# The experts' second layer with the weights' two parts side by side, as 512 columns

**Trace summary.** The page is one execution under the profiler, slowest core; times in us unless marked ns, Lnnn a source line. Parts: engine busy times, 40 slices in busy tenths (PEclk is TensorE's granted clock), DMA queues, the critical chain, the costliest instruction groups (busy, mean ns, idle before and its releaser), DMA issues. The chain is left out here.

```text
span 1937.9 us, 34014 instructions
## 1 busy us (share of the span) xinstructions
PE 1616.8 (83%) x9896; PEld 1358.5 (70%) x9896; DVE 995.0 (51%) x2459; ACT 663.5 (34%) x1395; POOL 480.1 (25%) x812
## 2 busy tenths in 40 slices
PE   5899999999999647999998059999729999999990
PEld 4788888888888635778777035555617888888880
DVE  5455555555555464555553632323385556566543
ACT  2323333333333202223222523333204454554554
POOL 0021121121111004555554000000013454544530
PEclk9999999999999757999999579999559999999995
DMA  4033433433432551111111824333751111111118
GB/s 152 8 112 137 154 116 132 149 126 116 146 145 81 191 234 33 46 50 50 49 49 43 282 90 138 122 131 120 292 227 31 35 38 35 36 36 37 36 32 284
DMA packets 84823, 209.45 MB, mean 108 GB/s; under 512 B 8880, under 2 KB 66225, under 8 KB 80561
## 3 DMA queue, kind: packets, MB, share of 16 engines
q1 hardware_dynamic: 68176, 154.95, 23.0%
q0 software_dynamic: 11328, 30.95, 5.1%
q10 hardware_dynamic: 5280, 23.09, 3.0%
HBM read 150.89 MB, written 58.07 MB: 108 GB/s over the span
## 5 line engine op out<-in xcount | busy, mean ns | idle before, releaser
L1062 PE MATMUL bank<-ffn_w_in_parts,ffn_x_t 128*128 128x512 f32 x1416 | 363.6, 404 | 18.9 <-DVE ffn_w_in_parts L1189 18.8
L1062 PEld LDWEIGHTS bank<-ffn_w_in_parts,ffn_x_t 128*128 128x128 f32 x1416 | 259.4, 191 | 78.6 <-DVE ffn_w_in_parts L1189 28.1
L1086 PE MATMUL bank<-ffn_w_out_parts,ffn_hidden_t 128*128 128x256 f32 x2124 | 286.0, 289 | 25.8 <-DVE ffn_hidden_t L1178 25.7
L1086 PEld LDWEIGHTS bank<-ffn_w_out_parts,ffn_hidden_t 128*128 128x128 f32 x2124 | 264.5, 193 | 30.3 <-issue 20.0
L502 PE MATMUL bank<-h_t,attn_h_tile 128*128 128x512 f32 (+1 forms) x1092 | 250.7, 385 | 10.5 <-POOL attn_h_tile L399 6.8
L537 PE MATMUL bank<-support,attn_probs_t 128*128 128x512 f32 x650 | 245.4, 411 | 1.1 <-DVE attn_probs_t L429 1.1
L502 PEld LDWEIGHTS bank<-h_t,attn_h_tile 128*128 128x128 f32 x1092 | 199.3, 192 | 51.9 <-POOL attn_identity L389 7.0
L417 ACT CAST attn_probs_t<-bank 128x512 fp32r<-128x512 f32 (+1 forms) x182 | 98.8, 558 | 350.0 <-PE bank L511 350.0
L1128 ACT ACTIVATE ffn_silu_or_gelu<-bank,w_b_in 128x128 f32<-128x128 f32 x472 | 134.2, 367 | 190.6 <-PE bank L1073 190.6
L429 DVE TENSOR_TENSOR attn_probs_t<-bank,attn_probs_t 128x512 fp32r<-128x512 f32 (+1 forms) x182 | 116.5, 652 | 161.4 <-ACT attn_probs_t L417 161.4
L539 PE MATMUL bank<-support,attn_probs_t 128*128 128x256 f32 x676 | 185.6, 281 | 0.0
(11 more groups left out here) (233 smaller groups left out, 2221.9 us busy)
## 6 DMA issues: line engine op xcount, KB each, us to landing
adj_tile<-in_adj SPq DMA_DIRECT2D x25, 1663.5 KB, 8.5
mask<-attn_mask ACTq DMA_DIRECT2D x26, 832.0 KB, 3.4
nbr_mask<-mask SPq DMA_DIRECT2D x26, 832.0 KB, 4.4
comb_y<-y SPq DMA_DIRECT2D x12, 768.0 KB, 10.4
w_w_in<-in_w SPq DMA_DIRECT2D x2, 4096.0 KB, 17.7
w_w_in<-in_w_t SPq DMA_DIRECT2D x2, 4096.0 KB, 17.4
x_normed<-x SPq DMA_DIRECT2D x6, 768.0 KB, 7.1
xn<-x_normed SPq DMA_DIRECT2D x6, 768.0 KB, 35.3
```

The source lines that it names most:

```text
L1062: ins = pe.matmul(bank[2 + 2 * slot + b][:, :], XT[:, slot, xp, k, :], WIP[:, wp, k, b * CH:(b + 1) * CH], start=n == 0 and k == 0, stop=n ...
L1086: ins = pe.matmul(bank[7][:, 0:D], HTT[:, hp, k, :], WOP[:, wp, k, :], start=n == 0 and k == 0, stop=n == 2 and k == KH - 1)
```

**Old kernel.**

| what | value |
|---|---|
| median of three runs | 1936.64 us |
| the profiled execution, its span | 1937.9 us |
| TensorE products, busy | 1616.8 us (83%) |
| TensorE weight loads, busy | 1358.5 us (70%) |
| VectorE, busy | 995.0 us (51%) |
| ScalarE, busy | 663.5 us (34%) |
| GpSimd, busy | 480.1 us (25%) |
| second layer of the experts, products (line 1086) | 2124, 286.0 us, 289 ns each |
| first layer of the experts, products (line 1062) | 1416, 363.6 us, 404 ns each |

**Computes.**

```python
# first mixture (D = 256, hidden 512), for each expert
h = jax.nn.silu(xt @ w1) * (xt @ w3)
y = y + g[:, None] * (h @ w2)
# second mixture (D = 256, hidden 1024), for each expert
h = jax.nn.gelu(x_flat @ w1[e].T + b1[e], approximate=False)
y = h @ w2[e].T + b2[e]
out = out + comb[:, e:e + 1] * y
```

**Change tried.** The parts of the second weights are laid side by side for each block of 128 hidden rows. The high part of the hidden tile multiplies both as 512 columns, which fill bank 7; the low part multiplies the high part of the weights as 256 columns, into the left half. VectorE first takes the right half (with the bias in the second mixture), then adds the left half. The splits write the same elements to the new places.

```diff
-        WIP, WOP = s.sb("w_in_parts", [P, 2, KD, WIN], F32R), s.sb("w_out_parts", [P, 2, KH, D], F32R)
+        WIP, WOP = s.sb("w_in_parts", [P, 2, KD, WIN], F32R), s.sb("w_out_parts", [P, KH, 2, D], F32R)
...
-        YS = s.sb("y", [P, 2, D])
+        YS, YP = s.sb("y", [P, 2, D]), s.sb("y_part", [P, 2, D])
...
-                        for n, (hp, wp) in enumerate(PARTS):
-                            for k in range(c * KH // 2, (c + 1) * KH // 2):
-                                ins = pe.matmul(bank[7][:, 0:D], HTT[:, hp, k, :], WOP[:, wp, k, :],
-                                                start=n == 0 and k == 0, stop=n == 2 and k == KH - 1)
+                        for k in range(c * KH // 2, (c + 1) * KH // 2):
+                            wide = (bank[7][:, :], HTT[:, 0, k, :], WOP[:, k, :, :].rearrange("p a d -> p (a d)"))
+                            narrow = (bank[7][:, 0:D], HTT[:, 1, k, :], WOP[:, k, 0, :])
+                            if k < KH - 1:
+                                pe.matmul(*wide, start=k == 0, stop=False)
+                            ins = pe.matmul(*narrow, start=False, stop=False)
+                            if k == KH - 1:
+                                ins = pe.matmul(*wide, start=False, stop=True)
...
-                    return [(WOP[:, :, c * KH // 2:(c + 1) * KH // 2, :], WO[:, c * KH // 2:(c + 1) * KH // 2, bass.ds(e * D, D)])
-                            for c in range(2)]
+                    return [(WOP[:, c * KH // 2:(c + 1) * KH // 2, :, :].rearrange("p k a d -> p a k d"),
+                             WO[:, c * KH // 2:(c + 1) * KH // 2, bass.ds(e * D, D)]) for c in range(2)]
...
                     if gated:
-                        dve.tensor_copy(YS[:, slot, :], bank[7][:, 0:D]).then_inc(y_ready, 1)
+                        dve.tensor_copy(YP[:, slot, :], bank[7][:, D:2 * D]).then_inc(y_part, 1)
                     else:
-                        dve.tensor_tensor(YS[:, slot, :], bank[7][:, 0:D], w.BO[:, bass.ds(e * D, D)], ALU.add).then_inc(y_ready, 1)
+                        dve.tensor_tensor(YP[:, slot, :], bank[7][:, D:2 * D], w.BO[:, bass.ds(e * D, D)], ALU.add).then_inc(y_part, 1)
+                    dve.wait_ge(y_part, t + 1)
+                    dve.tensor_tensor(YS[:, slot, :], bank[7][:, 0:D], YP[:, slot, :], ALU.add).then_inc(y_ready, 1)
```

More of the change, by code:

```diff
@@ L974, in experts @@
         second_done, y_ready = s.sem("second_product"), s.sem("y_ready")
+        y_part = s.sem("y_part_ready")
         h_bank = [bank[1], bank[6]]
```

**After the run.** The kernel now needs 0.55% more time.

The changed kernel takes 1948.04 us (median of four runs) beside 1937.31 us, a ratio of 1.0055 with a 95% interval of 1.004 to 1.0069. One of the four executions of the kernel before took 2500.36 us; it counts in that median, while the ratio is taken from fast executions alone. I had forecast 1926.5 us, faster. The profiled execution spans 1947.3 us, 9.4 us more than the 1937.9 us of before, and those 9.4 us are read from the traces here.

The account below looks back on a forecast made before the run. TensorE was taken to bound steady tiles, standing only at changes of expert. From 1936.6 us, 17 us saved by the product pairs and 6.6 us added on VectorE gave about 1926.5 us, range 1919 to 1935.

Parts of the forecast that it names:

- the gain on TensorE: Second layer's products in both expert layers: each 512 and 256 column pair saves about 0.024 us, 17 us together.
- the price on VectorE at the changes of expert: Second result operation and hand-over ahead of the second weights' split: 0.47 us at each of 14 changes, 6.6 us back.
- TensorE bounds the steady tile: Both expert layers: TensorE's transposes and two layers follow without a gap; VectorE idles about half a microsecond or more in several places.
- The way to the other side: Pairs gain nothing behind a late hidden tile; VectorE's 6.6 us paid twice, 1945 us; slower by over 0.2%: chance 0.04.

**Why the prediction was wrong.**

Two terms of its sum failed: the gain on TensorE, forecast at 17 us and measured at 5.3 us, and the price on VectorE at the changes of expert, forecast at 6.6 us and measured at 14.6 us (1953.79 - 1939.24, for VectorE's part alone). Either error by itself would not have made the change clearly slower: 1936.6 - 5.3 + 6.6 is about 1938 us, and 1936.6 - 17 + 14.6 is about 1934 us, inside the range that was given, 1919 to 1935 us (estimates from these terms).

**The main cause: VectorE waits for its own first result operation, and that holds its whole instruction stream.** Before the change, the branches, register moves and the load of the next expert (0.31 us alone) ran while VectorE was still busy with the split or the result copy. Now VectorE takes the result in two operations, and the second has to wait for the end of the first. Of the branches and register instructions behind that wait none starts before it is over: the first starts 47 ns or more behind the end of the first operation at all 118 tiles. Where TensorE is waiting for VectorE, at a change of expert, the low part of the hidden tile begins 1.98 us after the first result operation began, where it was 0.66 us. TensorE's idle time before the second layer went from 25.8 to 37.8 us. With one result operation and the same wait behind it the kernel took 1946.19 us; with two operations and no wait 1936.84 us; with one operation and no wait 1934.45 us; the kernel before beside them took 1939.24 us. So the wait costs 11.7 us (1946.19 - 1934.45), and the second operation without a wait 2.4 us. With the old products and both operations and the wait it was 1953.79 us: all of the loss is made on VectorE. Which of the held instructions costs how much is not shown: no run moved the branches or the register load ahead of the wait.

**That TensorE bounds the steady tile: right.** The prediction had TensorE as the limit of all tiles but those at a change of expert. Its tiles shortened with its products, from 4.84 to 4.81 us and from 6.73 to 6.67 us, and VectorE's second operation did not show in them.

**The gain on TensorE, 17 us forecast, was over three times too large.** The prediction compared three 256 column products at 0.1235 us each with a pair, 512 and 256 columns, at 0.347 us. The 0.1235 us came from the length of a run of 24 products, and that run holds a first product which is followed only after 0.20 us; the others start 0.120 us apart. That start is paid in the wide form too: the first wide product is followed after 0.31 us, the others after 0.235 us. The pair takes 0.352 us in the second layer. So a pair saves 0.360 - 0.352 = 0.008 us and not 0.024 us: 0.064 us over 8 pairs of a tile in the second mixture and 0.03 us over 4 in the first, as its tiles show (0.06 and 0.03 us). Over 59 tiles each this is 5.3 us. The kernel with the new products and the old result operation took 0.9982 of the time before (0.9972 to 0.9993), 3.5 us less by the ratio and 4.8 us less by the medians. A start every 0.235 us for 512 columns and every 0.120 us for 256 is close to a price by the column, and the change lessens no column.

**The price at the changes of expert, 6.6 us forecast, left out most of what is paid.** The prediction gave each of 14 changes one delay of 0.47 us, the length of the second operation and a hand-over, in front of the split of the second weights. The length was right (0.42 us, started 0.46 us after the first). Two things were missed. First, the wait moves the register work out from under other operations, a term that the prediction put at nothing. The trace of before had a sign of it: behind the result copy of 823.28 us VectorE stood for 0.34 us with "issue" as the cause, and such register work fills that time. Second, the delay also strikes one tile earlier: where the first weights have just been split, the result is followed directly by the hidden tile's low part, and the prediction had looked only at the tile after. In the first mixture the earlier tile grew from 7.16 to 8.2 us at four changes and from 7.17 to 7.66 us at three, and the later one by about 0.4 us at each; in the second mixture both grew by 0.3 to 0.5 us wherever TensorE's clock was the same before and after. In the first mixture the larger growth comes at the four changes where VectorE's loop also turns round, so that its counter and branch stand in the held stream as well; the low part there starts 1.95 to 1.98 us behind the result operation, and 1.43 us at the other three. From the first result to the last, the first mixture went from 305.9 to 313.9 us.

**The rest of the sum.** The second mixture went from 418.8 to 421.3 us. Its last tile is part of this: the granted clock of TensorE was 0.50 (1.2 GHz) from 1894.5 to 1897.7 us in the profiled run after, and 1.00 (2.4 GHz) in the last second layer of before. TensorE had stood idle about as long ahead of that layer, 2.40 us before and 2.36 us after. Before, then after:

```profile
1885.90:1889.30 3.40, 3.33 (x24) 2.97 (x24) 0.69 (x1) 0.76 (x2) 0.00 (x0) 1.00 0.01 2
```

```profile
1894.50:1897.70 3.20, 3.20 (x11) 2.45 (x10) 0.36 (x1) 0.00 (x0) 0.00 (x0) 0.50 0.00 0
```

(The columns are window, length, busy us of TensorE, weight loads, VectorE, ScalarE and GpSimd, then the granted clock, the share of time of the DMA engines and their GB/s.) The last result came 7.83 us after the one before it, and 6.60 us in the kernel before. In the profiled runs of both other kernels with the wait the clock fell in the last tile too (7.83 and 7.82 us), and in neither of the two others without it (6.57 and 6.58 us). So some 1.2 us of the wait's price go with the clock there; why it falls is not shown.

The same happens at changes of expert inside this mixture: a tile with a stretch at 1.2 GHz takes 10.2 to 10.8 us where it otherwise takes 8.7 to 9.2 us, about 1.5 us more. The kernel before had two such tiles and the changed one a single one, so this about cancels the loss in the last tile. The kernel with the new products and the old result operation had four, which hides its gain there: its second mixture took 418.8 us as before, although its steady tiles took 6.67 us in place of 6.73 us. The kernel with the wait alone had none, so the clock inside the mixture does not explain what the wait costs. One execution of each kernel was profiled. All that lies outside the two mixtures is 1.1 us shorter after; no experiment bears on that.

**The way to the other side** that the prediction named had products that gain nothing, because the hidden tile now comes late in steady tiles too, and 6.6 us paid twice at the changes. Its figure of 1945 us does not follow: 1936.6 + 13.2 is 1949.8 us. Steady tiles did not lose. The doubled price is near the 14.6 us measured, and the time ended on that side, at 1948.04 us, through the changes of expert.

**What to carry to other kernels.**

A wait of an engine for its own last operation is not priced by that operation's length: ask what branches and register loads stand behind it in the program, and what they were hidden under. Make a result of two dependent operations where the engine has slack on both sides, or put independent work between them (no run here tried that); where the engine is itself waited for, at a change of weights above all, follow each operation to every tile of the change. And take the pace of a product from the distance of starts in the middle of a run, since an error of 3.5 ns (0.1235 against 0.120 us) was here multiplied by 2124 products, some 7 us.

**What the runs showed of the hardware that was not expected.**

- VectorE's branches and register instructions pass an operation that is executing, but not one that still waits for a semaphore. In the kernel before they started a median of 400 ns before the end of the result operation (118 tiles); with the wait for that end behind it, 48 ns after it, in the change and with the memset in place of the addition alike. They start where the waiting operation starts: 782.24 us against 782.23 us at the change shown above. The Trainium skill, Perfetto Trace Analysis, section DVE / Act Engine Instruction, has the sequencer ready for the next instruction as soon as the operation is pushed into the wait queue, ahead of its semaphores. For the branches and register instructions here the trace does not agree (48 ns after the wait's end, and not before it), and the measurement decides.
- Two operations of 128x256 that don't depend on one another start 0.34 us apart, and with the wait between dependent ones 0.46 us (medians of 118 tiles each, in the kernel with two operations and no wait and in the change). The Trainium skill, VectorE: DVE Perf Modes, section "The DRAIN you can't avoid", has eight copies take 13.88 us with a semaphore behind each and with one behind the last alone. In this kernel the wait is not free: 0.12 us by itself, and 11.7 us over the kernel with what it holds up.
- Wide products start 0.235 us apart and narrow ones 0.120 us in float32r, so 512 columns cost 1.96 times 256: two instructions of 256 columns cost only some 5 ns more than one of 512 (2 x 0.120 - 0.235 us).
